# First normalization of two attentions on ScalarE instead of VectorE, and a value bias as a product on TensorE

### Which function is being tuned?

```python
h = tokens(x)                              # (128, 65, 128)
h = h + attn0(layernorm(h), ...)           # first attention
h = h + ffn0(layernorm(h), ...)
h = h + attn1(layernorm(h), ...)           # second attention
h = h + ffn1(layernorm(h), ...)

def layernorm(x):  return (x - mean(x)) / sqrt(var(x) + 1e-5)

def attn0(x):
    k, q, v = x @ Wk + bk, x @ Wq + bq, x @ Wv + bv
    k, q = rotate(k), rotate(q)
    wei = softplus(where(tril, k @ q.T * 128 ** -0.5, -inf))
    return (wei @ v) @ Wp + bp

def attn1(x):
    scores = (x @ Wq + bq) @ (x @ Wk + bk).T / sqrt(128)
    acc = mean over three windows of softmax(scores in the window) @ x
    res = x + acc @ Wo + bo
    return layernorm(res) * gamma + beta
```

### What was edited?

The first normalization of both attentions becomes four `Identity` activations on ScalarE, with `rstd` as the scale and `-mean * rstd` as the bias; GpSimd makes that shift with two more small operations. In the first attention the bias of the values becomes a product of a row of ones with `bvp` on TensorE, into the same PSUM bank ahead of the value products, which add to it; ScalarE moves the sum to `vv`. New tiles (`shift1`, `zero`, `ones_row`) and their memsets are left out here.

```diff
+def power_and_shift(nc, pool, steps, var_ready, n, rstd, shift, t, mv, mhalf, eps, zero, done):
+    pool.wait_ge(var_ready, n + 1)
+    st = Steps(pool, steps, 3 * n)
+    st.mark(nc.gpsimd.tensor_tensor(shift, zero, mv[:, :, 0], ALU.subtract))
+    st.link(nc.gpsimd.tensor_tensor(t, mv[:, :, 1], eps, ALU.add))
+    st.link(nc.gpsimd.tensor_tensor(rstd, t, mhalf, ALU.pow))
+    nc.gpsimd.tensor_tensor(shift, shift, rstd, ALU.mult).then_inc(done, 1)
...
 # attend0, GpSimd (the same in attend1)
                     if has(i, 3):
-                        power_rsqrt(nc, pool, s["power1_step"], s["var1"], i + 3, rstd1[:, :], ln1[:, :], mv1[:, :, 1], mhalf[:, :], eps[:, :], s["rstd1"])
+                        power_and_shift(nc, pool, s["power1_step"], s["var1"], i + 3, rstd1[:, :], shift1[:, :], ln1[:, :], mv1, mhalf[:, :], eps[:, :], zero[:, :], s["rstd1"])
...
 # attend0, TensorE
                         last.then_inc(s["x_T"], 1)
+
+                        after(pe, s["vv_ready"], i + 2)
+                        nc.tensor.matmul(ps_v, ones_row[:, :], bvp[0:1, :].unsqueeze(1).to_broadcast([1, GB, D]), start=True, stop=False)
                         pe.wait_ge(s["x_Tc"], i + 3)
                         for j in range(4):
                             last = nc.tensor.matmul(ps[:, 1 + j, 0:W], wkq[:, j, :], xT[:, :], start=True, stop=True)
                         last.then_inc(s["kq"], 1)
-
-                        after(pe, s["vv_ready"], i + 2)
                         for g in range(GB):
                             last = nc.tensor.matmul(ps_v[:, g * D:(g + 1) * D], xT[:, g * T:(g + 1) * T], wvp[:, :],
-                                                    start=True, stop=True)
+                                                    start=False, stop=(g == GB - 1))
                         last.then_inc(s["v"], 1)
...
 # attend0, ScalarE
                 def body(i):
+                    if has(i, 2):
+                        a.wait_ge(s["rstd1"], i + 3)
+                        after(a, s["x_T"], i + 2)
+                        for g in range(GB):
+                            last = nc.scalar.activation(xn[:, g, :], x[:, g, :], ACT.Identity, bias=shift1[:, g:g + 1], scale=rstd1[:, g:g + 1])
+                        last.then_inc(s["normed"], 1)
                     if has(i, 1):
...
                         nc.scalar.activation(xT[:, :], ps_T, ACT.Copy).then_inc(s["x_Tc"], 1)
+                    if has(i, 1):
+                        a.wait_ge(s["v"], i + 2)
+                        after(a, s["out"], i + 1)
+                        nc.scalar.activation(vv[:, :, :].rearrange("p g c -> p (g c)"), ps_v, ACT.Copy).then_inc(s["vv_ready"], 1)
                     if has(i, -1):
...
 # attend0, VectorE
                     if has(i, 1):
                         rotate(i + 1)
-                        v.wait_ge(s["v"], i + 2)
-                        after(v, s["out"], i + 1)
-                        nc.vector.tensor_tensor(vv[:, :, :], rows(ps_v), per_image(bvp[:, :], T, D), ALU.add).then_inc(s["vv_ready"], 1)
...
-                    if has(i, 2):
-                        v.wait_ge(s["rstd1"], i + 3)
-                        after(v, s["x_T"], i + 2)
-                        for g in range(GB):
-                            last = nc.vector.tensor_scalar(xn[:, g, :], x[:, g, :], mv1[:, g, 0:1], rstd1[:, g:g + 1], ALU.subtract, ALU.mult)
-                        last.then_inc(s["normed"], 1)
...
 # attend1, ScalarE
                 def body(i):
                     if has(i, 2):
+                        a.wait_ge(s["rstd1"], i + 3)
+                        after(a, s["x_T"], i + 2)
+                        after(a, s["xb_ready"], i + 2)
+                        for g in range(GB):
+                            last = nc.scalar.activation(xn[:, g, :], x[:, g, :], ACT.Identity, bias=shift1[:, g:g + 1], scale=rstd1[:, g:g + 1])
+                        last.then_inc(s["normed"], 1)
+                    if has(i, 2):
                         a.wait_ge(s["x_T"], i + 3)
...
 # attend1, VectorE
                 def body(i):
-                    if has(i, 2):
-                        v.wait_ge(s["rstd1"], i + 3)
-                        after(v, s["x_T"], i + 2)
-                        after(v, s["xb_ready"], i + 2)
-                        for g in range(GB):
-                            last = nc.vector.tensor_scalar(xn[:, g, :], x[:, g, :], mv1[:, g, 0:1], rstd1[:, g:g + 1], ALU.subtract, ALU.mult)
-                        last.then_inc(s["normed"], 1)
                     if has(i, 1):
```

More of the change, by code:

```diff
@@ L222, in attend0 @@
         wkq, bkq, wvT, wp, bv, bp = (held[n] for n in ("w_kq", "b_kq", "wvT", "wp", "bv_cols", "bp_rows"))
-        wvp = sb("wvp", [D, D]); bvp = sb("bvp", [T, D])
+        wvp = sb("wvp", [D, D]); bvp = sb("bvp", [T, D]); ones_row = sb("ones_row", [1, T])
         gate_w, cos, sin, tri, ident = (held[n] for n in ("gate_w", "cos", "sin", "tri", "ident"))
         x = sb("x", [T, GB, D]); xr = sb("xr", [T, GB, D]); xn = sb("xn", [T, GB, D])
-        stats1 = sb("stats1", [T, GB, 6]); mv1 = sb("mv1", [T, GB, 2]); ln1 = sb("ln1", [T, GB]); rstd1 = sb("rstd1", [T, GB])
+        stats1 = sb("stats1", [T, GB, 6]); mv1 = sb("mv1", [T, GB, 2]); ln1 = sb("ln1", [T, GB]); rstd1 = sb("rstd1", [T, GB]); shift1 = sb("shift1", [T, GB])
         stats2 = sb("stats2", [T, GB, 6]); mv2 = sb("mv2", [T, GB, 2]); ln2 = sb("ln2", [T, GB]); rstd2 = sb("rstd2", [T, GB])
-        gate1 = sb("gate1", [T, 1]); gate2 = sb("gate2", [T, 1]); mhalf = sb("mhalf", [T, GB]); eps = sb("eps", [T, GB])
+        gate1 = sb("gate1", [T, 1]); gate2 = sb("gate2", [T, 1]); mhalf = sb("mhalf", [T, GB]); eps = sb("eps", [T, GB]); zero = sb("zero", [T, GB])
         xT = sb("xT", [D, W])
@@ L286, in _ @@
                 nc.gpsimd.memset(eps[:, :], EPS)
+                nc.gpsimd.memset(zero[:, :], 0.0)
+                nc.gpsimd.memset(ones_row[:, :], 1.0)
                 nc.gpsimd.memset(mhalf[:, :], -0.5).then_inc(s["ready"], 1)
@@ L312, in _ @@
                 pe.wait_ge(s["unfolded"], 2)
+                pe.wait_ge(s["ready"], 1)
                 pe.wait_ge(s["scaled"], 1)
```

### Where does the old version spend its time?

How to read it: one execution, slowest core, us unless ns; L and a number is a source line. 1 busy time by engine, 2 the same in 40 slices (tenths; PEclk the granted TensorE clock), 3 DMA queues, 4 the chain that set the end, 5 groups by cost and what they waited for, 6 DMA issues and landing times.

```text
span 3409.8 us, 86779 instructions
## 1 busy us (share of the span) xinstructions
PE 2207.4 (65%) x25233; PEld 1703.3 (50%) x25233; DVE 2571.7 (75%) x17978; ACT 1597.2 (47%) x4542; POOL 1707.4 (50%) x4040
## 2 busy tenths in 40 slices
PE   9997776588766555555356566666666666666664
PEld 3444655477756444444244454544554454545443
DVE  0003999656211189898699999999999999999997
ACT  0001222122111133434476777677776777677774
POOL 0001444233388745555356655566556655566554
PEclk9998788698788766555565655556555565555555
DMA  8772222321133301111000000000000000000000
GB/s 342 286 295 83 71 67 69 73 66 57 41 76 69 52 27 31 30 28 30 9 8 8 7 7 8 8 7 7 7 8 8 7 7 8 8 7 7 7 9 8
DMA packets 163833, 166.56 MB, mean 49 GB/s; under 512 B 42949, under 2 KB 148471, under 8 KB 159673
## 3 DMA queue, kind: packets, MB, share of 16 engines
q1 hardware_dynamic: 143393, 146.00, 12.8%
q0 software_dynamic: 17312, 17.92, 2.7%
q10 hardware_dynamic: 3064, 1.86, 0.2%
HBM read 130.51 MB, written 35.18 MB: 49 GB/s over the span
## 4 chain that ended last, share of the span: by engine, by line
DVE 31%; PE 13%; ACT 5%; issue 3%; POOL 0%; DVEq 0%; ACTq 0%; POOLq 0%
PE pr_ps L1485 6%; DVE pr_si L1726 6%; DVE pr_sw L1716 6%; DVE pr_oh_lo L1775 5%; DVE pr_sv L1721 4%; PE pr_ps L1437 3%; PE pr_ps L1494 3%; ACT pr_qs L1548 3%; DVE pr_w_hi L1779 2%; DVE pr_si L1712 1%; DVE pr_oh_hi L1773 1%; DVE pr_sv L1705 1%; DVE pr_cw L1739 1%; DVE pr_w L1777 1%; PE pr_ps L1438 1%
## 5 line engine op out<-in xcount | busy, mean ns | idle before, releaser
L1485 PE MATMUL pr_ps<-pr_w_hi,pr_oh_lo 128*32 128x8 f16 x16640 | 269.1, 205 | 256.5 <-DVE pr_o L1792 239.8
L1485 PEld LDWEIGHTS pr_ps<-pr_w_hi,pr_oh_lo 128*32 128x32 f16 x16640 | 264.5, 158 | 269.2 <-DVE pr_w_hi L1779 255.4
L1607 ACT ACTIVATE pr_apart<-pr_lo,pr_minus 128x256 f16<-128x256 uint16 x780 | 317.3, 495 | 0.0
L1444 PE MATMUL pr_ps<-of_ident,pr_q 128*128 128x128 f32 x260 | 72.3, 434 | 353.7 <-ACT pr_q L1557 353.7
L148 PE MATMUL em_ps<-em_x,em_w 128*128 128x512 f32 x576 | 253.9, 599 | 8.0 <-DMA em_x<-in_x_main 8.0
L1452 PE MATMUL pr_ps<-pr_kblk,pr_qT 128*128 128x256 f32 x520 | 233.9, 628 | 29.6 <-ACT pr_qT L1563 29.6
L1444 PEld LDWEIGHTS pr_ps<-of_ident,pr_q 128*128 128x128 f32 x260 | 46.6, 217 | 377.9 <-issue 347.7
L186 DVE SCALAR_TENSOR_TENSOR em_tokT<-em_ps,em_bias,em_pos 128x512 f32<-128x512 f32 x16 | 12.0, 750 | 260.3 <-PE em_ps L137 251.9
L1452 PEld LDWEIGHTS pr_ps<-pr_kblk,pr_qT 128*128 128x128 f32 x520 | 160.8, 324 | 89.6 <-ACT pr_qT L1563 55.6
L1726 DVE FIND_INDEX8 pr_si<-pr_sv,pr_sw 128x8 uint32<-128x64 f32 x1040 | 203.4, 219 | 0.0
L1712 DVE FIND_INDEX8 pr_si<-pr_sv,pr_s 128x8 uint32<-128x64 f32 x1040 | 203.4, 219 | 0.0
(11 more groups left out here) (321 smaller groups left out, 7502.7 us busy)
## 6 DMA issues: line engine op xcount, KB each, us to landing
em_x<-in_x_main SPq DMA_DIRECT2D x16, 2560.0 KB, 13.6
em_x<-in_x_main SPq DMA_DIRECT2D x16, 1536.0 KB, 7.1
mx_w_e<-in_w_ffn SPq DMA_DIRECT2D x16, 578.0 KB, 3.9
a_x<-h SPq DMA_DIRECT2D x64, 130.0 KB
a_xr<-h SPq DMA_DIRECT2D x64, 130.0 KB
h<-a_h SPq DMA_DIRECT2D x64, 130.0 KB
em_x<-in_x_main SPq DMA_DIRECT2D x16, 512.0 KB, 3.9
h<-em_tok POOLq DMA_DIRECT2D x16, 260.0 KB, 10.0
```

What stands on the lines that cost most here:

```text
L1485: last = nc.tensor.matmul(ps_w[g * 32:(g + 1) * 32, u * HI * SPLIT:(u + 1) * HI * SPLIT], oh_lo[:, :, c], w_hi[:, :, :, c].rearrange("p a ...
L1607: last = nc.scalar.activation(apart[:, e - e0, :], lo[:, :], ACT.Abs, bias=minus[:, e:e + 1])
```

### How fast was the old version?

| | |
|---|---|
| time, median of 3 runs | 3416.63 us (3412.84 to 3416.71) |
| time of the profiled execution | 3411.5 us |
| its span | 3409.8 us |
| mean granted TensorE clock | 0.676 of full speed |
| VectorE busy | 2571.7 us (75%) |
| TensorE busy | 2207.4 us (65%) |
| GpSimd busy | 1707.4 us (50%) |
| ScalarE busy | 1597.2 us (47%) |
| first attention: first to last normalization | 310.2 to 624.8 us |
| second attention: first to last normalization | 1198.7 to 1600.3 us |
| 320 to 620 us: VectorE, TensorE, ScalarE, GpSimd busy | 279.29, 216.57, 62.81, 125.28 of 300 us |
| 1350 to 1400 us: VectorE, TensorE, ScalarE, GpSimd busy | 44.78, 29.38, 20.35, 28.66 of 50 us |

### What was expected?

VectorE was taken to bound the step in both attentions. Gains of 28 us in the first and 42 us in the second, together 70 us off 3416.63, gave 3347 us, with a range of 3312 to 3385.

### Faster or slower?

The edit cost 0.62% of the run time.

The changed kernel takes 3435.35 us (median of 4 runs, 3433.42 to 3442.29) against 3416.39 us before (4 runs): 1.0062 times as long, with an interval of 1.0044 to 1.0079 (the ratio is over all runs of both and not that of the two medians). It is slower by 19 us, where 70 us less were forecast.

The account below looks back on a forecast made before the run.

Parts of the forecast that it names:

- the price of the first attention's loop: First attention, rotation over scores, copies, products and back: step of 9.1 us, 0.9 us less, 28 us over some 31 steps.
- The way to a slower kernel: First attention, TensorE at its lower clock: serial chain passes 12 us a step, total about 3437 us; chance of slower 0.04.
- VectorE's relief: First attention: VectorE loses four normalizations (1.11 us) and the value bias sum (0.68 us), 1.79 us a step, not all expected.
- The second attention: Second attention: step falls from 13.27 to 11.9 us, 1.35 us less, 42 us in 31 steps.
- ScalarE's order: Second attention: ScalarE's serial order becomes the next bound, exponentials starting at 1401.8 instead of 1402.94.
- a normalization of 3.80 us on VectorE: Second attention: the change takes from VectorE, the bound there, a normalization of 3.80 us, stretched while GpSimd works beside it.
- The four normalizations on ScalarE: Second attention, behind ScalarE's copy of u: about 1.1 us for all four, by the 0.31 us of a 65x65 exponential.

### Why was the prediction wrong: the bias product and the products behind it ran mostly at half clock in every step?

**The cause.** The change made the kernel 19 us slower (1.0062 times as long) because the first attention lost 57 us and the shared expert behind it 14 us, together more than the 42.5 us that the second attention gained. In the first attention TensorE now waited 1.2 to 1.5 us for ScalarE's copy of the values, then ran a bias product of a single row, and only then the key and query products that VectorE's rotation waits for. The granted clock was at its lower level through most of that in each step: the bias product took 1.6 to 2.0 us in nearly all of them (1.07 us at full clock) and the four products 3.4 to 3.8 us, and the step went from 10.15 to 11.9 us. Each of four repairs won the loss of the first attention back, in whole or in most part. With the wait and the product behind the key and query products the kernel took 3383 us; without the product 3380; with ScalarE's copy moved ahead so that TensorE need not wait, 3379; with the same product at the same place made from 128 rows, 3394. With the single row but no wait 2 of the 57 us were left, with the wait but no product nothing, and with the wait and 128 rows 15. So it takes the wait and the product of a single row together, ahead of the key and query products. Most of the loss is the product's own length in the loop: it took 1.87 us on average, and a step became 1.8 us shorter when it was moved behind or left out. The lower clock of the four products is not what those two repairs took away: the products still took 3.46 and 3.35 us on average, against 3.67.

**The step that failed: the price of the first attention's loop.** The prediction took the bias product at 1.0 us and the four products at 2.02 us, from one step of the trace, and came to a step of 9.1 us and 28 us of gain. Those are the durations at full clock. Measured after the change were 1.87 and 3.67 us on average, 0.9 and 1.65 us more, which is 2.5 of the 2.8 us by which the step missed its forecast. The trace before had shown it: for most of the loop the four products took 3.84 us in every other step, and the mean granted clock over the stretch was 0.82. That had cost nothing, since VectorE set the pace: it was busy 264 of 280 us and never waited for these products. With VectorE's work taken away it waited 59 us for them in 320 us, so that TensorE's loop had become the bound, in which the stretches at half clock count.

**The way to a slower kernel was named, with its time, and given far too little.** The prediction's strongest counter was TensorE at its lower clock, a step of 12 us and a total of 3437 us; measured were 11.9 and 3435. A slower kernel got a chance of 0.04, and one as fast as before 0.03. The trace before held the rows that spoke for it, the products of 3.84 us, and the prediction used only one of 2.02.

**VectorE's relief was worth nothing as placed.** VectorE lost some 1.7 us of work in each step, where 1.79 were forecast. But with the bias product behind the key and query products, or left out, the step was still 10.1 us. With the product behind them VectorE was busy 221 of 280 us and so no longer set the pace, while the four products ran at half clock for the most part of each step's 3.46 us. That the loop over TensorE, with this one stretch at half clock, then takes about as long as VectorE's list did before is read from that one trace and was not tried by itself. Only with the bias given back to VectorE and the normalization on ScalarE did one run reach a step of 9.08 us and 3345 us; four other runs of the same kernel took 3372 to 3376 us, with a mean granted clock of 0.677 to 0.681 instead of 0.697, and why is open.

**The second attention came out as forecast.** A gain of 42 us was forecast from ScalarE's order and from a normalization of 3.80 us on VectorE; 42.5 us were measured in the trace, and 41.5 us in a kernel with this part alone (3372.3 us). That the size came out so well is partly luck, for two terms were off and made up for each other. The four normalizations on ScalarE took 1.65 us, not 1.1: each is 479 ns. The exponential that the estimate was taken from has 65 elements in a row and one operand per row, the normalization 128 elements and two such operands. The Trainium skill ("ScalarE: Activation LUTs", What ACT_TABLE_LOAD costs) has both: 186 ns and 0.833 ns an element, and 93 ns more for each operand of that kind; an estimate from that page is 186 + 186 + 107 = 479 ns, and the trace agrees with 477 to 495 ns. On the other side the output products ran in 1.08 us instead of 1.97 in the two steps compared, at the higher clock level instead of the lower.

**Not forecast at all: 14 us in the shared expert, whose code is the same.** It took 242 us instead of 228. All six kernels with a changed first attention show it (237 to 243 us), and the one with the second attention alone does not (228 us). Its first products ran slower (432 ns each on average instead of 401), and the mean granted clock over it goes with the time: 0.85 before and 0.86 with the second attention alone, 0.81 to 0.84 in the six. What in a changed first attention leads to that lower clock was not tried.

On the clock, the Trainium skill ("TensorE: Matmul & The Clock Gate", Part 1, What's actually happening) says that throttled is the default state and that activity releases it, and puts the penalty of the ramp to full clock at under 1% of a typical kernel's span, not to be fitted. The trace agrees with the first in the steps shown: behind the four products of 3.40 us, with no wait between, the value products took 1.04 us, which is full clock. The second does not carry over to a loop in which the clock falls in each step: the changed kernel and the same one with its bias product of 128 rows, with the same columns to work through, are 41 us apart, 1.2% of the time, and 42 us of difference lie in the first attention, where the mean granted clock is 0.71 in one and 0.82 in the other.

### What carries over to other kernels?

When work is taken off the engine that sets the pace, price the next loop with the slowest durations that the trace shows for its instructions, not with those of one step: what ran at half clock unnoticed becomes the bound. Put nothing that waits for another engine, least of all a product of one row, ahead of the products on which the loop turns; the same bias product behind them took 1.07 us and the kernel was 52 us faster. Two halves of a change that touch different stages should be timed apart: one half here is worth 41.5 us on its own.

### What did the runs show of the hardware?

- Two products of 512 columns, at the same place behind the same wait and in most steps both at half clock (up to 1.97 us each): behind the one made from a single row the next four products took 3.40 to 3.84 us, behind the one from 128 rows 2.41 to 3.67 us. The kernels are 41 us apart. That the row does this by itself is not shown, since the step got shorter with it.
- One and the same program took two times: five runs of the kernel with the bias on VectorE took 3345 us once, at a mean granted clock of 0.697, and 3372 to 3376 us four times, at 0.677 to 0.681. Why is not shown.
- VectorE's scaling of a 65x128 tile took 338 ns in the first attention and 1121 ns (median) in the second, where GpSimd's additions of 65x512 ran at the same time (1397.47 to 1399.96 us beside the normalization from 1397.70 on). The Trainium skill ("GPSIMD Engine Reference", 8. Key points) says that GpSimd shares its SBUF interfaces with VectorE and contends with some of its instructions; the trace agrees. ScalarE's normalization took 479 and 481 ns in the two attentions, so it was not stretched.
